# Attention layers of a graph network in one program, with norm and node tables inside the edge loop

## What was changed

- The three attention layers become one program (`attention`) with one block; the loop's loads and buffers run on from one layer into the next.
- The layer norm is done for two node blocks (a pair) at a time inside the edge loop, in five parts put into different groups: VectorE does the sums and products, GpSimd the inverse root by three Newton steps. Then TensorE turns the new `h` of the pair and makes its table rows (`W_node` times the attention weights is multiplied once, ahead), ScalarE copies them, GpSimd splits them into three bf16 parts. Node parts are held twice. The tables of layer 0 are made pair by pair ahead of its loop.
- `z` is taken three groups late instead of two; the fold's PSUM bank is single.
- `layer_weights` and the load of the edge records move into the weighted sweep (`FirstSteps`), and so does the norm ahead of that sweep; the sweep's ring has 9 rows instead of 10.
- In the early stage a load of records waits for chunks of 13 tiles instead of 26.

```diff
-def row_sweeps(nc, g, S, name, inputs, finish, ring, clear_diagonal=False):
+def row_sweeps(nc, g, S, name, inputs, finish, ring, clear_diagonal=False, first=None):
...
         @block.sync
         def _(sp):
-            for b, s, after, at in loads:
+            for n, (b, s, after, at) in enumerate(loads):
+                if first and n == ring:
+                    first.raw_loads(sp)
...
         @block.scalar
         def _(act):
+            if first:
+                first.loads(act)
+                first.take_root(act)
+                first.load_records(act)
...
+            if first:
+                first.vector(dve, acc[:, 7, :])
             for p in range(NP):
                 if clear_diagonal:
                     for i, (_, _, b, s, turn) in enumerate(steps[p * B:(p + 1) * B]):
+                        if first and i == 10:
+                            first.more_vector(dve, acc[:, 7, :])
...
-    RB = 7
-    LAG = 2
+    RB, LAG = 7, 3
+    PAIRS = (B + 1) // 2
+    NS, NEWTON = 9, 3
...
+            # TensorE
+            def turn_later(l, p):
+                n = (l + 1) * PAIRS + p
+                pe.wait_ge(h_ready, l * PAIRS + p + 1)
+                pe.wait_ge(tabled_sb, n)
+                pe.sem_inc(turn_begun, 1)
+                turn_h(h_pair, p, node_ps)
+
+            def tables_later(l, p):
+                n = (l + 1) * PAIRS + p
+                pe.wait_ge(turned_sb, n + 1)
+                tables(l + 1, p, 0, node_ps)
+
+            def body(l, b, r, turn, i):
...
                 for q in range(Q):
+                    if q == Q - 1 and before and fixed and b == 0:
+                        turn_later(l - 1, PAIRS - 1)
+                        tables_later(l - 1, PAIRS - 1)
+                    gather(l, b, r, q, turn)
                     if q >= LAG:
+                        z(l, b, r, q - LAG)
+                    elif before:
+                        z(*before, 1 - r, Q - LAG + q)
+                    if q == LAG and before:
+                        fold(*before, 1 - r)
+                    if q in (2, 3) and fixed and b == 0 and l > 0:
+                        (turn_later if q == 2 else tables_later)(l - 1, PAIRS - 2)
+                    if q in (4, 5) and not fixed and r == (l + 1) % 2 and l < L - 1:
+                        (turn_later if q == 4 else tables_later)(l, i - 1)
...
+        @block.gpsimd
+        def _(pool):
...
+            def root(l, p):
+                v, y, t = var[:, 0:size(p)], inv[:, 0:size(p)], newton[:, 0:size(p)]
+                at = (l * PAIRS + p) * 4 * NEWTON
+                after(normal, (l * PAIRS + p) * NS + 8)
+                for k in range(NEWTON):
+                    if k:
+                        after(refined, at + 4 * k)
+                    nc.gpsimd.tensor_tensor(t, y, y, ALU.mult).then_inc(refined, 1)
+                    after(refined, at + 4 * k + 1)
+                    nc.gpsimd.tensor_tensor(t, t, v, ALU.mult).then_inc(refined, 1)
+                    after(refined, at + 4 * k + 2)
+                    nc.gpsimd.tensor_scalar(t, t, -0.5, 1.5, ALU.mult, ALU.add).then_inc(refined, 1)
+                    after(refined, at + 4 * k + 3)
+                    nc.gpsimd.tensor_tensor(y, y, t, ALU.mult).then_inc(refined, 1)
...
+            def split(l, p):
...
+                after(h_ready, l * PAIRS + p + 1)
+                nc.gpsimd.tensor_copy(some(h, p, k), h_pair[:, 0:k, :]).then_inc(h_kept, 1)
+                after(tabled_sb, n + 1)
+                nc.gpsimd.tensor_copy(part(0), table[:, 0, 0:k, :]).then_inc(lower, 1)
+                after(lower, at + 1)
+                nc.gpsimd.tensor_tensor(left[:, 0, 0:k, :], table[:, 0, 0:k, :], part(0), ALU.subtract).then_inc(lower, 1)
+                after(lower, at + 2)
+                nc.gpsimd.tensor_copy(part(1), left[:, 0, 0:k, :]).then_inc(lower, 1)
+                after(lower, at + 3)
+                nc.gpsimd.tensor_tensor(part(2), left[:, 0, 0:k, :], part(1), ALU.subtract).then_inc(lower, 1)
...
+            # VectorE
+            def norm(l, p, part):
...
+                if part == 0:
+                    dve.wait_ge(out_taken, l * B + (B if k == 1 else 2 * p + 2))
+                    nc.vector.tensor_reduce(m, of, AX.X, ALU.add).then_inc(normal, 1)
...
+                elif part == 3:
+                    dve.wait_ge(rooted, l * PAIRS + p + 1)
+                    nc.vector.tensor_tensor(n, n, spread(i, D), ALU.mult).then_inc(normal, 1)
...
+            def body(l, b, r, turn, i):
...
                 for q in range(Q):
+                    score(l, b, r, q)
                     if q:
+                        weigh(l, b, r, q - 1)
+                    elif before:
+                        weigh(*before, 1 - r, Q - 1)
+                    if q == 1 and fixed and b == 0 and l > 0:
+                        norm(l - 1, PAIRS - 2, 3)
+                        norm(l - 1, PAIRS - 2, 4)
+                    if q == LAG + 1 and before:
+                        take(*before)
+                        if fixed and b == 0:
+                            for part in range(3):
+                                norm(l - 1, PAIRS - 1, part)
+                    if q == LAG + 2 and fixed and b == 0 and l > 0:
+                        norm(l - 1, PAIRS - 1, 3)
+                        norm(l - 1, PAIRS - 1, 4)
+                    if q >= 4 and (not fixed and r == l % 2 or fixed and b == B - 1):
+                        norm(l, i - 1, q - 4)
+                    if q in (2, 3) and not fixed and r == (l + 1) % 2:
+                        norm(l, i - 1, q + 1)
```

More of the change, by code:

```diff
@@ L2461, in _ @@
         def _(pe):
+            if first:
+                first.turn_weights(pe, acc[:, 7, :])
+                pe.wait_ge(first.x_ready, 1)
             pe.wait_ge(made, 1)
@@ L2466, in _ @@
                 for i in range(0, B, 2):
+                    if first and i == 4:
+                        first.multiply_weights(pe, acc[:, 7, :])
                     pair = own[i:i + 2]
@@ L2522, in _, with __init__ @@
                     finish(p, blocks, sums).then_inc(finished, 1)
+class LayerWeights:
+    def __init__(self, S, sb):
+        L = S.layers
+        self.attr = sb("w_attr", [P, 4, L, P], BF16)
+        self.table = sb("w_table", [D + 1, L, 3 * D])
+        self.att = sb("w_att", [D, L, 2 * D])
+        self.sum = sb("w_sum", [P, L, D])
+        self.wa2, self.bias, self.ln_g, self.ln_b = (sb(n, [P, L, D]) for n in ("wa2", "bias", "ln_g", "ln_b"))
+        self.ba2 = sb("ba2", [P, L])
+        self.dst_loc = sb("dst_loc", [P, S.fast_tiles])
@@ L2525, in weighted_layer @@
 def weighted_layer(nc, g, S):
     with ExitStack() as ctx:
-        eps1 = ctx.enter_context(nc.sbuf_tensor("fast_one_plus_eps", [P, 1], F32))
+        first = FirstSteps(nc, g, S, ctx)
         def add_x(step):
             step(nc.vector.tensor_tensor(g.hs[:, :, :], g.hs[:, :, :], g.x[:, :, :], ALU.add))
[L2533 to L2542, removed]
@@ L2549, in weighted_layer @@
         layer_norm(nc, g, S, "fast_norm1", g.hs, g.x, add_x)
-def layer_weights(nc, g, S):
-    L = S.layers
-    with ExitStack() as ctx:
[L2556 to L2619, removed]
-            step(nc.vector.tensor_tensor(left[:, :, :], left[:, :, :], split[:, 1, :, :], ALU.subtract))
-            step(nc.vector.tensor_copy(split[:, 2, :, :], left[:, :, :]))
-            step(nc.vector.tensor_scalar(picked[:, 0, :, :], split[:, 0, :, :], mask[:, 0, 0:1], None, ALU.mult))
-            step(nc.vector.scalar_tensor_tensor(out=picked[:, 1, :, :], in0=split[:, 1, :, :], scalar=mask[:, 1, 0:1],
-                                                in1=picked[:, 0, :, :], op0=ALU.mult, op1=ALU.add))
-            for t in range(4):
-                rows = slice(32 * t, 32 * t + 32)
-                step(nc.vector.scalar_tensor_tensor(out=g.w_attr[rows, t, :, :], in0=split[rows, 2, :, :], scalar=mask[rows, 2, 0:1],
-                                                    in1=picked[rows, 1, :, :], op0=ALU.mult, op1=ALU.add))
@@ L2710, in edges_by_bucket, with attention @@
-def edges_by_bucket(nc, g, S, l):
-    B, J, Q = S.blocks, S.per_block, S.quads
-    tiles_of = lambda q: min(4, J - 4 * q)
-    RB = 7
-    LAG = 2
-    assert (2 * Q) % RB == 0
-    with ExitStack() as ctx:
-        sb = lambda name, shape, dt=F32: ctx.enter_context(nc.sbuf_tensor(f"e{l}_{name}", shape, dt))
-        sem = lambda name: ctx.enter_context(semaphore(nc, f"e{l}_{name}"))
-        ps = lambda name, k: ctx.enter_context(nc.psum_tensor(f"e{l}_{name}", [P, k, 512], F32))
+def attention(nc, g, S):
+    B, J, Q, L = S.blocks, S.per_block, S.quads, S.layers
+    w = g.lw
+    tiles_of = lambda q: min(4, J - 4 * q)
+    RB, LAG = 7, 3
+    PAIRS = (B + 1) // 2
+    NS, NEWTON = 9, 3
+    LOWER = 2 * PAIRS
+    assert Q == RB and B % 2 == 1
+    with ExitStack() as ctx:
+        sb = lambda name, shape, dt=F32: ctx.enter_context(nc.sbuf_tensor(f"e_{name}", shape, dt))
```

(192 more changed lines are left out.)

439 lines of the change are left out of this document (252 added, 187 removed).

## What the kernel has to compute

```python
x = _layernorm(x + _L0_gnn_ref(x, src, dst))                       # ten hops
x = _layernorm(x + _L1_gnn_ref(x, edge_index, edge_weight, eps))   # one weighted sum over neighbours
x = _layernorm(x + _L2_gnn_ref(x, edge_index, edge_attr_3, ...))   # three attention layers, below
x = _layernorm(x + _L3_gnn_ref(x, edge_index, edge_weight, ...))   # three diffusion hops

# _L2_gnn_ref
for l in range(3):
    h_in = h
    hx = h @ W_node[l]
    ef = relu(edge_attr @ W_e1[l] + b_e1[l]) @ W_e2[l] + b_e2[l]
    xi, xj = hx[dst], hx[src]
    a = sigmoid(relu(concat([xi, xj, edge_attr]) @ Wa1[l] + ba1[l]) @ Wa2[l] + ba2[l])
    out = segment_sum(a * (xj + ef), dst) + bias[l]
    out = layer_norm(out, ln_g[l], ln_b[l])
    if l < 2:
        out = relu(out)
    h = out + h_in
```

## Baseline

| what | value |
|---|---|
| median of 3 runs | 3274.36 us (3270.06 to 3276.17) |
| the profiled execution's own time | 3272.23 us |
| its span | 3270.6 us |
| TensorE busy / VectorE busy / ScalarE busy / GpSimd busy | 2545.3 / 2039.5 / 864.5 / 430.4 us |
| mean granted clock of TensorE | 0.926 |

### Its profile

One profiled execution on the slowest core, in us unless ns is written; L12 is line 12 of the kernel. 1 busy time (PEld: TensorE's weight loads), 2 busy tenths in 40 slices (PEclk: granted clock), 3 DMA queues, 4 the chain that ended last, 5 costly groups with the idle time before them and its releaser, 6 DMA issues. The chain is left out here.

```text
span 3270.6 us, 82581 instructions
## 1 busy us (share of the span) xinstructions
PE 2545.3 (78%) x32124; PEld 2249.2 (69%) x32125; DVE 2039.5 (62%) x4786; ACT 864.5 (26%) x2461; POOL 430.4 (13%) x423
## 2 busy tenths in 40 slices
PE   2011688886999999565899986999978999947996
PEld 2011688886999999323899984999966999933445
DVE  6899899996444443224677774777774777760002
ACT  0000588883000000002333332333323333310001
POOL 0177777740000000000000000000000000000000
PEclk9999999998999999785999996999987999979996
DMA  1244466662000000660333311333312333329771
GB/s 46 100 153 154 140 227 226 226 229 98 2 2 2 2 2 2 255 267 14 144 118 124 136 72 48 120 130 130 118 48 78 135 120 118 121 89 429 304 297 59
DMA packets 119320, 415.68 MB, mean 127 GB/s; under 512 B 32503, under 2 KB 57908, under 8 KB 96308
## 3 DMA queue, kind: packets, MB, share of 16 engines
q1 hardware_dynamic: 51796, 322.07, 26.0%
q10 hardware_dynamic: 54000, 89.32, 7.6%
q0 software_dynamic: 13312, 1.30, 0.5%
HBM read 318.82 MB, written 93.79 MB: 126 GB/s over the span
## 5 line engine op out<-in xcount | busy, mean ns | idle before, releaser
L2810 PE MATMUL e_z_ps<-e_weighted_hot,e_edge 128*128 128x128 f32 x3900 | 559.4, 285 | 52.5 <-DVE e_weighted_hot L2894 52.5
L2788 PE MATMUL e_edge_ps<-att_node_parts,e_hot_in 128*128 128x128 bf16 (+1 forms) x5850 | 542.3, 220 | 36.8 <-DMA e_attr_in<-attr_cols 36.8
L2894 DVE TENSOR_SCALAR e_weighted_hot<-iota_free,att_dst_loc,e_attention 128x128 f32<-128x128 f32 x1950 | 542.5, 340 | 0.5 <-ACT e_attention L2855 0.4
L2810 PEld LDWEIGHTS e_z_ps<-e_weighted_hot,e_edge 128*128 128x128 f32 x3900 | 475.6, 191 | 83.5 <-DVE e_weighted_hot L2894 79.2
L2791 PE MATMUL e_edge_ps<-att_node_parts,e_hot_in 128*128 (+1 forms) x5850 | 491.4, 194 | 0.0
L2047 POOL DMA_INDIRECT bucket_slots<-sent_rec,sent_index x416 | 426.5, 1025 | 270.9 <-DVE sent_index L2099 144.4
L2788 PEld LDWEIGHTS e_edge_ps<-att_node_parts,e_hot_in 128*128 128x128 bf16 x5850 | 398.0, 99 | 42.5 <-DMA e_attr_in<-attr_cols 37.3
L2852 ACT COPY e_edge<-e_edge_ps 128x256 f32<-128x256 f32 (+1 forms) x525 | 187.4, 357 | 766.5 <-DVE e_scored L2880 683.2
L2880 DVE SCALAR_TENSOR_TENSOR e_scored<-e_edge_ps,att_wa 128x256 f32<-128x256 f32 (+1 forms) x525 | 211.5, 403 | 237.5 <-PE e_edge_ps L2795 232.9
L2791 PEld LDWEIGHTS e_edge_ps<-att_node_parts,e_hot_in 128*128 128x128 bf16 x5850 | 358.3, 98 | 0.0
L2335 PE MATMUL chip_hop_ps<-fast_parts_even,counts_on_chip 128*128 128x192 bf16 x3125 | 266.5, 250 | 35.9 <-DVE fast_parts_even L2353 25.7
(11 more groups left out here) (273 smaller groups left out, 3151.8 us busy)
## 6 DMA issues: line engine op xcount, KB each, us to landing
e_hot_in<-hot_rows SPq DMA_DIRECT2D x75, 1664.0 KB, 6.5
by_norm_rows<-weight_rows SPq DMA_DIRECT2D x57, 1600.0 KB, 21.0
by_weight_rows<-weight_rows SPq DMA_DIRECT2D x25, 1600.0 KB, 28.5
hot_rows<-build_hot_out ACTq DMA_DIRECT2D x150, 256.0 KB
weight_rows<-build_w_out ACTq DMA_DIRECT2D x150, 256.0 KB
send_keys<-key_rows SPq DMA_DIRECT2D x16, 1664.0 KB
e_attr_in<-attr_cols SPq DMA_DIRECT2D x75, 224.0 KB, 6.8
bucket_slots<-sent_rec,sent_index POOLq DMA_INDIRECT x416
```

The source lines that it names most:

```text
L2788: nc.tensor.matmul(place[:, D:3 * D], hot_at(r, 0, j), of_src(k), start=(t % 2 == 0 and k == 0), stop=False, skip_group_check=True)
L2810: mm = nc.tensor.matmul(z_ps[:, r, 0:P], edge[:, g_ring, t, :], weighted[:, g_ring, t, :], start=(q == 0 and t == 0), stop=(4 * q + t == J ...
L2894: ins = nc.vector.tensor_scalar(weighted[:, g_ring, t, :], g.iota_free[:, :], g.dst_loc[:, bass.ds(tile, 1)], att[:, g_ring, t:t + 1], ALU ...
```

## A guess before measuring

TensorE was taken to set the attention loop's pace, busy 14.96 of a block's 15.62 us, with its work broken between loops. 3274 - 70 - 154 - 8 + 10 = 3052, rounded 3050 us, range 3005 to 3095.

## Timing with the edit

New time over old: 0.9357, so faster.

The changed kernel takes 3061.95 us (median of 4, 3059.5 to 3067.29) against 3272.99 us before (3270.06 to 3276.17): a ratio of 0.9357, 95% interval 0.9341 to 0.9373, or 211 us less.

The account below looks back on a forecast made before the run.

Parts of the forecast that it names:

- TensorE's order of work: Between the attention loops, program after program waits for the one before; closing these breaks was to give the main savings.
- the finer chunks of records: Loads of edge records in the early stage, waiting for smaller chunks; counted as nothing.
- the changes of layer: Between attention layers: 88.8 us beyond a block shrinks to a serial chain of about 12; 77 saved each, 154 together.
- the loops: Attention edge loops: norm steps, turning and tables add 10 us over 75 blocks, local waits eating the later sums' gain.
- the first sweep: Sweep before layer 0: loads start some 15 us earlier but also carry records and small weights; 8 us saved.
- the start of layer 0: From the norm's end to the first score: 98.8 us become about 37, 13 table pairs at 2.5 us each; 62 saved.
- the end: After the last layer's loop: about 8 us of a norm go away.
- The way to slower: Attention loop: GpSimd interference or waits cost each of 75 blocks over 3.1 us; 3290 us at 3.3; slower 0.03.

## Looking back

### Why the prediction was right, and where its steps were wrong

The time was forecast as 3050 us, range 3005 to 3095, and came out as 3061.95. The main cause was named: TensorE's order of work, broken between programs, is closed. The two changes of layer alone fell from 220.6 to 98.1 us, of 208 between the two profiled executions. With the attention put back as separate programs and only the setup moved, the kernel took 3240.2 us; merged, with the sums two groups late, 3148.1; with them three groups late, 3062. That is 33 us from the setup (the finer chunks of records with it), 92 from the merging and 86 from the later sums on top. The shares depend on the order: three groups late without any merging, the kernel before won 57.5 us. And the terms were not right one by one. Against the forecast the changes of layer gave 32 us less, the loops 28 more, the first sweep 16 less, the start of layer 0 11 more and the end 5 less. Together these misses come to only 14 us; that the sum came so near is in part luck.

- **A change of layer costs 88.8 us and will cost 12 (154 saved on two).** Mis-sized at both ends: 122.4 was saved. The last sum of a layer is taken 6.3 us after the one before it, as no gathers of a next block lie between; counted from that last sum, the interval looks 9.3 us longer than it is. Counted from the last but one, the change cost 79.5 us beyond two blocks of work. Of it 18.5 stays, not 12. The prediction let only the last pair of blocks stay as a serial chain; TensorE waits 6.8 us for that pair and 4.4 more for the pair before it. The rest is mostly longer work: TensorE is busy 37.4 us here against 30.3 for two blocks in the loop, at a mean granted clock of 0.79 where the loop has 1.00.
- **The loop gets 10 us longer; local waits eat what the later sums give.** This step failed, and its sign with it: from first to last the three loops lost 18 us. The third group of lateness alone, put into the kernel before, brought two blocks from 31.24 to 29.83 us and the time to 3216.0 us. TensorE's busy time, 14.96 us a block, was no floor: a block then took 14.91, as the busy time of two fell from 29.92 to 29.23. In layer 2 the changed kernel needs the same 29.83 us with all norm steps in it: they are done while TensorE is busy. In layers 0 and 1 two blocks take about 31.3; of the 1.5 us, 1.05 are tables and turning (TensorE is busy 30.28 us, not 29.23), and 0.4 is TensorE's wait for the new `h` ahead of turning. With the sums two groups late in the changed kernel two blocks took 32.68 us in layer 2 and 33.52 in layer 1: there the norm steps did hold TensorE, as the prediction feared.
- **The sweep ends 8 us earlier.** It ended 7.8 us later. 2.7 us of that arose ahead of it: the ten hops gave their last result at 1326.4 us, and at 1323.8 before. All four kernels with the merged attention show this (2.6 to 3.6 us), and the two others timed, with the attention as separate programs, do not (0.6 and 1.3 us earlier); what causes it no run shows. The finer chunks of records, counted as nothing, show no gain in the changed kernel. The other 5.1 us are the sweep's own. 56 small loads stood in SyncE's queue behind nine rows of 1.6 MB, from 1332.5 to 1381.3 us; the tenth row was issued at 1381.29, and VectorE waited 19.10 us for it. With these loads left out the kernel took 3056.7 us and the sweep got 6.3 us shorter, not more, since VectorE then waited 14.12 us in its order for the records. Issued on ScalarE's queue they made no gap, but landed last: VectorE stood 26.90 us for them, and the kernel took 3082.9 us. The prediction had counted bytes, not the order in the queues.
- **Before layer 0, 98.8 us become about 37.** 26.0 measured: the 13 pairs went at 1.7 us each, not 2.5. The sign and the reason held; with the attention put back 61.6 us passed there, so about half is the moved setup and half the tables made pair by pair.
- **8 us of a norm at the end.** 2.8 measured: the last pair's norm waits 4.67 us for GpSimd's root, and the pair before it waits 4.71, as no edge work is left to cover them.
- **The way to slower: GpSimd slows VectorE, or VectorE's in-order waits on GpSimd hold TensorE.** Both were seen, far below the 3.1 us a block that would have been needed. GpSimd's split lengthened VectorE's work by 0.91 us in two blocks of layers 0 and 1, and at the change of layer VectorE stood 1.47 and 2.59 us for GpSimd's roots, ahead of the new `h` that TensorE waits for.

### What to carry to other kernels

Before moving work into a loop, give the loop slack: here the lateness of the weighted sums decided whether VectorE's added 2.4 us for two blocks of layer 2 cost 1.4 us or nothing (32.68 or 29.83 us, against 31.24 before). Size a boundary from the last event in steady state before it to the first after it, less the steady steps between; otherwise the early end of a loop, whose last blocks no longer share TensorE with a next one, is counted as part of the boundary: 88.8 us here instead of 79.5. When small transfers are moved beside large ones, look at the order in the queue and at the first in-order wait behind them, not at their bytes.

### What the runs showed of the hardware

- GpSimd held VectorE. Four weightings of hots take 1.11 us, but where GpSimd does the first subtraction of the split (into three bf16 parts) at the same time they take 2.02. The timelines of VectorE and GpSimd in layer 1 of the changed kernel:

```profile
1996.59 1.11 DVE L3066 TENSOR_SCALAR e_weighted_hot<-iota_free,att_dst_loc,e_attention 128x128 f32<-128x128 f32 x4
1998.25 2.02 DVE L3066 TENSOR_SCALAR e_weighted_hot<-iota_free,att_dst_loc,e_attention 128x128 f32<-128x128 f32 x4
```

```profile
1998.52 0.92 POOL L3026 TENSOR_TENSOR e_left<-e_table,e_node_parts 128x384 f32<-128x384 f32 x1 [0.19 <-POOL e_node_parts L3024]
```

  The 0.91 us lost is the length of GpSimd's operation. In the whole changed kernel one weighting takes up to 1031 ns, with a median of 341; before, none took over 348. Of 1950 weightings 46 took over 400 ns, 22 us of VectorE's time more in all, and none of them in layer 2, where nothing is split. GpSimd's second subtraction fell on VectorE's scoring and reduction instead, and these took their usual 0.42 us each. The Trainium skill, GPSIMD Engine Reference, section Specifications, says that GpSimd's SBUF interfaces are shared with VectorE, with contention against some of its instructions; the trace agrees for this pair of operations (2.02 us against 1.11). What it costs the kernel's time was not tried by itself.
- The same small loads cost SyncE's queue 17.9 us to issue with nothing else under way (1475.54 to 1493.41, kernel before), and 48.8 us behind nine rows of 1.6 MB (1332.47 to 1381.24, changed kernel). Issues right behind the rows took some 1.8 us each (10.64 us for six), the later ones 0.3. The small loads' packets ran from 1366.0 to 1382.0, the first of them as the last packets of the nine rows started (1367.4). The Trainium skill, DMA: Bandwidth & Descriptors, section Queues, rings and completion order, says that on each DMA engine descriptors are consumed in ring order; the trace agrees, as loads issued from 1332.47 on moved nothing before 1366.0, when the rows ahead of them in the queue were ending.
